# A recommendation tower on eight cores: weight loads placed behind half and whole gathered pairs

**Trace summary.** One profiled execution on the slowest core, in us unless ns is written; L12 is line 12 of the kernel. 1 busy time (PEld: TensorE's weight loads), 2 busy tenths in 40 slices (PEclk: granted clock), 3 DMA queues, 4 the chain that ended last, 5 costly groups with the idle time before them and its releaser, 6 DMA issues.

```text
span 208.7 us, 4097 instructions; the slowest of 8 cores (202.8 to 208.7 us)
## 1 busy us (share of the span) xinstructions
PE 188.9 (90%) x1814; PEld 130.2 (62%) x1814; DVE 130.2 (62%) x147; ACT 13.4 (6%) x32; POOL 65.9 (32%) x73
## 2 busy tenths in 40 slices
PE   7975899777989999069999999999999999999995
PEld 6743566444656766056666766767667777768783
DVE  0335767657658878017689688878767888882010
ACT  2010100000010000000000000000000000000011
POOL 4351446544754431165453643333000000000000
PEclk9998899999999999959999999999999999999999
DMA  5859414441433249934443334951000000000000
GB/s 64 230 127 257 153 21 122 119 106 32 124 119 90 47 126 285 406 135 127 120 122 81 93 96 95 368 214 22 0 3 0 3 0 2 3 0 3 0 0 0
DMA packets 8425, 20.44 MB, mean 98 GB/s; under 512 B 2585, under 2 KB 2730, under 8 KB 8280
## 3 DMA queue, kind: packets, MB, share of 16 engines
q1 hardware_dynamic: 6230, 17.95, 27.1%
q0 software_dynamic: 2176, 2.23, 7.0%
q10 hardware_dynamic: 2, 0.00, 0.0%
HBM read 20.18 MB, written 0.00 MB: 97 GB/s over the span
## 4 chain that ended last, share of the span: by engine, by line
PE 56%; DMA 23%; POOL 13%; issue 6%; ACT 0%; POOLq 0%
PE u L459 31%; DMA nat<-in_tbl,ids_sb 22%; PE z_ps L477 14%; POOL nat L322 13%; PE u L489 6%; PE x_ps L440 2%; PE u L527 1%; PE z_ps L483 1%; DMA ids_sb<-in_ids 1%; PE u L533 1%; ACT h L356 0%; ACT y_row L358 0%; POOLq L314 0%
## 5 line engine op out<-in xcount | busy, mean ns | idle before, releaser
L393 DVE TENSOR_TENSOR prod<-u,q_sb 128x1024 f32<-128x1024 f32 x90 | 105.4, 1219 | 41.1 <-PE u L459 40.9
L459 PE MATMUL u<-q_sb,w_sb 64*128 64x256 f32 x800 | 99.8, 392 | 1.5 <-ACT q_sb L344 1.5
L322 POOL DMA_INDIRECT nat<-in_tbl,ids_sb x68 | 65.3, 961 | 77.3 <-DMA nat<-in_tbl,ids_sb 53.6
L459 PEld LDWEIGHTS u<-q_sb,w_sb 64*128 64x128 f32 x800 | 75.0, 190 | 22.9 <-issue 11.3
L477 PE MATMUL z_ps<-prod,two 128*32 128x256 f32 x720 | 46.4, 382 | 0.0
L477 PEld LDWEIGHTS z_ps<-prod,two 128*32 128x32 f32 x720 | 21.9, 109 | 18.8 <-issue 3.6
L373 DVE TENSOR_SCALAR hot<-hot_ids_sb,hot_rows_sb 125x512 f32<-125x512 int32 x24 | 9.8, 481 | 16.0 <-DMA tab<-in_tbl 14.5
L440 PE MATMUL x_ps<-ident,nat 128*128 128x128 f32 x34 | 7.6, 308 | 12.7 <-DMA nat<-in_tbl,ids_sb 11.9
L344 ACT ACTIVATE q_sb<-x_ps 128x256 f32<-128x256 f32 x20 | 7.7, 385 | 126.1 <-PE x_ps L440 100.8
L440 PEld LDWEIGHTS x_ps<-ident,nat 128*128 128x128 f32 x34 | 3.5, 144 | 18.9 <-issue 12.0
L424 PE MATMUL x_ps<-hot,tab 125*64 125x256 f32 x96 | 12.7, 424 | 2.4 <-DVE hot L373 2.4
(11 more groups left out here) (15 smaller groups left out, 13.9 us busy)
## 6 DMA issues: line engine op xcount, KB each, us to landing
w_sb<-in_w_loads SPq DMA_DIRECT2D x25, 512.0 KB, 4.3
w_sb<-in_w SPq DMA_DIRECT2D x1, 1792.0 KB
tab<-in_tbl SPq DMA_DIRECT2D x6, 240.0 KB
nat<-in_tbl,ids_sb POOLq DMA_INDIRECT x68, 3.3
hot_ids_sb<-in_hot_ids SPq DMA_DIRECT2D x3, 256.0 KB
w_sb<-in_w SPq DMA_DIRECT2D x1, 512.0 KB
tab<-in_tbl SPq DMA_DIRECT2D x6, 10.0 KB
ident<-in_identity SPq DMA_DIRECT2D x1, 64.0 KB, 5.2
```

Source lines behind the costliest of these rows:

```text
L322: nc.gpsimd.indirect_dma_start(out=nat[:, p % NAT_SLOTS, b, f, :], out_offset=None, in_=tables[2 * p + f], in_offset=bass.IndirectOffsetOn ...
L393: nc.vector.tensor_tensor(prod[:, n % PROD_SLOTS, :, j - first, :, :].rearrange("p a h x -> p h a x"), u[:, s, :, :].rearrange("p h (a x) ...
L459: mm = nc.tensor.matmul(u[:, s, h, half * B:half * B + B], w_sb[rows, c % W_SLOTS, at, half, :], q_sb[rows, e // 2, e % 2, :], start=True, ...
```

**Timings so far.**

| what | value |
|---|---|
| time, median of 3 runs | 212.02 us (209.14 to 228.65) |
| the profiled execution's own time | 210.54 us |
| its span on the slowest core (core 0) | 208.7 us |
| spans of the other cores | 202.8 to 207.4 us |
| mean granted clock, cores | 0.975 to 0.984 |
| TensorE matmul busy | 188.9 us, 90% |
| VectorE busy | 130.2 us, 62% |
| GpSimd busy | 65.9 us, 32% |
| the chain that ended last, by engine | PE 56%, DMA 23%, POOL 13%, issue 6% |
| weight load of 512 KB, issue to landing, median | 4.3 us (3.1 to 12.5) |
| gather, issue to landing, median | 3.3 us (2.3 to 7.5) |

**Reference program.**

```
e = stack([tbl_f[ids[:, f]] for f in range(40)], axis=1)     # 2048 x 40 x 64
p, q = e[:, rowidx], e[:, colidx]                            # all 780 pairs i < j
z = einsum('bie,fie,bif->bi', p, param, q)                   # param: 64 x 780 x 64
h = concatenate([z, dense_ctx], axis=1)                      # 796 wide
h = relu(h @ W_top1 + b_top1)                                # 512
h = relu(h @ W_top2 + b_top2)                                # 256
y = h @ W_top3                                               # 1
```

**Patch.** The weight loads 1 to 24 are all issued behind gathers: after the even-numbered gathered pairs one load, after the odd-numbered ones a load when their first half has landed and another when all has. Loads 10 and up still also wait for TensorE to leave their slot. The dense input and the weights of the layers come behind the last load. The gathers of all pairs signal four semaphores, one for each place in the pair, in place of one for each pair; GpSimd keeps two gathers in flight from pair 12 on (before, from pair 13 on).

```diff
@@
-EVEN_FROM = 12
+TWO_FROM = 12
 GATHER_PAIRS = [p for p in range(FIELDS // 2) if p not in HOT_PAIRS]
 SUM_LAG = 3
+
+LOAD_AFTER = [(n, halves) for n in range(len(GATHER_PAIRS)) for halves in ((1, 2) if n % 2 else (2,))]
@@
-def load_position(c):
-
-    return max(W_STEPS * (c - W_SLOTS + 1) + 1, 0)
@@
-        gathered = [sem(f"gathered_{p}") for p in range(EVEN_FROM)]
+        gathered = [sem(f"gathered_{i}") for i in range(2 * BT)]
-        even_gathered = [sem(f"even_gathered_{i}") for i in range(2 * BT)]
@@
+        def wait_gathered(engine, n, halves):
+            engine.wait_ge(gathered[2 * halves - 1], (n + 1) * DMA)
@@ sync engine
-            for c in range(1, W_SLOTS):
-
-                sp.wait_ge(gathered[GATHER_PAIRS[c - 1]], 2 * BT * DMA)
+            for c in range(1, W_LOADS):
+
+                n, halves = LOAD_AFTER[c - 1]
+                wait_gathered(sp, n, halves)
                 if c == 1:
...
                 load_w(c)
-            for j in range(N):
-                for c in range(W_SLOTS, W_LOADS):
-                    if load_position(c) == j:
-                        load_w(c)
-                if j == START[9]:
-                    sp.dma_start(z_t[DENSE_ROW:P, LAST, :], dense_t).then_inc(dense_loaded, DMA)
...
+            sp.dma_start(z_t[DENSE_ROW:P, LAST, :], dense_t).then_inc(dense_loaded, DMA)
...
@@ gpsimd
-                if 0 < n and p <= EVEN_FROM:
-
-                    pool.wait_ge(gathered[GATHER_PAIRS[n - 1]], 2 * BT * DMA)
+                if 0 < n and p < TWO_FROM:
+
+                    for landed in gathered:
+                        pool.wait_ge(landed, n * DMA)
                 for f in range(2):
                     for b in range(BT):
                         col = (2 * p + f) * BT + b
-                        m = col - EVEN_FROM * 2 * BT - 2
-                        if m >= 0:
-
-                            pool.wait_ge(even_gathered[m % 4], (m // 4 + 1) * DMA)
+                        at = f * BT + b
+                        m = 2 * BT * n + at - 2
+                        if p >= TWO_FROM:
+
+                            pool.wait_ge(gathered[m % 4], (m // 4 + 1) * DMA)
...
-                        ).then_inc(even_gathered[(m + 2) % 4] if p >= EVEN_FROM else gathered[p], DMA)
+                        ).then_inc(gathered[at], DMA)
@@ tensor engine, transpose_pair
-                if p < EVEN_FROM:
-                    pe.wait_ge(gathered[p], 2 * BT * DMA)
-                else:
-                    for i in range(2 * BT):
-                        pe.wait_ge(even_gathered[i], (p - EVEN_FROM + 1) * DMA)
+                for i in range(2 * BT):
+                    pe.wait_ge(gathered[i], (GATHER_PAIRS.index(p) + 1) * DMA)
```

More of the change, by code:

```diff
@@ L293, in _ @@
                 load_w(c)
-            for j in range(N):
-                for c in range(W_SLOTS, W_LOADS):
-                    if load_position(c) == j:
-                        load_w(c)
-                if j == START[9]:
-                    sp.dma_start(z_t[DENSE_ROW:P, LAST, :], dense_t).then_inc(dense_loaded, DMA)
[L300 to L304, removed]
+            sp.dma_start(z_t[DENSE_ROW:P, LAST, :], dense_t).then_inc(dense_loaded, DMA)
+            sp.dma_start(w1_sb[:], w1).then_inc(mlp_loaded, DMA)
+            sp.dma_start(w2_sb[:], w2).then_inc(mlp_loaded, DMA)
+            sp.dma_start(w3_sb[:], w3).then_inc(mlp_loaded, DMA)
+            sp.dma_start(b1_sb[:], b1).then_inc(mlp_loaded, DMA)
+            sp.dma_start(b2_sb[:], b2).then_inc(mlp_loaded, DMA)
         @block.gpsimd
```

**Forecast.** Where the change acts, the gathers were taken to bound the kernel. Taking out 8.8 us against 4 us for mid-pair loads gave net about 5 us, from 210.5 to 205.5 us, range 202.5 to 210 us.

**After the run.** The kernel now needs 2.2% more time.

The changed kernel took 215.48 us (213.59 to 215.98, four executions) against 211.2 us for the kernel before (209.14 to 228.65, four executions); the ratio is 1.022, with a 95% interval of 1.0157 to 1.0284. So the changed kernel is slower; whether by more than 2% the interval leaves open. The forecast was 205.5 us, so the time went the other way. Ratios are taken over executions in which neither die ran long at a lowered clock; since the effect found here is itself a difference between dies, medians of all executions are given beside them.

The account below looks back on a forecast made before the run.

Parts of the forecast that it names:

- the burst of weight loads: After step 28, load 9 and some seven others go out behind pair 11, costing TensorE 7.1 us plus 1.7 us.
- four loads in the middle of a pair: In the second, fourth, sixth and eighth gathered pairs, each load meets the last gathers: 1 us each, 4 us lost.
- 8.8 us: At pair 12, removing TensorE's 7.1 us without work and 1.7 us of slow matmuls takes out 8.8 us.
- from the burst to the end TensorE never waits long: After TensorE comes back for pair 12, it never waits long, so the gain there is won at the end.
- The named rival: Mid-pair loads hold their pairs 2 to 3 us, the second more: 10 us, kernel 212 us; no chance of its own.

**Why the prediction was wrong.**

- **That the burst of weight loads cost TensorE a wait of up to 7.1 us and a spell at half clock, and that spreading the loads removes both: right.** On a core of the faster die TensorE was busy for the whole of 75 to 90 us, at a clock of 1.00 and 123 GB/s, where before the DMA engines had moved 393 GB/s with TensorE idle. The median of that die is now 203.3 us; that of the faster die before was 206.4 us.
- **That four loads in the middle of a pair cost about 1 us each, 4 us together: right.** On the faster die GpSimd's idle time behind five pairs, three of them with such a load, was 16.0 us, and 12.8 us with both loads of a pair put behind its last gather: 1.1 us each. With the loads so placed that die ended at 199.9 us in place of 203.3 us, 3.4 us for all four.
- **That 8.8 us were there to be had on the path: wrong, and this begins the miss.** The 7.1 us were the wait of core 0, on the die on which VectorE and ScalarE started on time in that execution; there the longest waits were 3.8 to 7.3 us. On the other die both engines often started 1 to 3 us after TensorE had finished their input, while they stood idle; I call these late starts. They had already made TensorE late, and its longest wait for gathers was 2.6 to 4.4 us: its cores began step 28 at 74.7 to 75.5 us, three of the other four at 70.9 to 72.3 us. Both dies ended together (206.4 and 207.3 us) because both then stood before the same late pair 12. Even without late starts less was won: with the loads spread but none in the middle of a pair, that die ended at 199.9 us, against about 205 us for the kernel before on the same chip.
- **That from the burst to the end TensorE never waits long, so that what is won there is won at the end: this is the step that failed.** It took the gathers for the only thing that could hold the stretch before step 34. The slowest core of the changed kernel waited 7.6 us for VectorE and for "issue" in its contraction, where a core of the other die waited for none of that. ScalarE copied pair 10 at 76.58 us, 4.2 us after TensorE had ended the transposes; VectorE took step 23 5.4 us late. Behind these waits the granted clock was down again: from 79 to 86 us it was 0.51, and 32 summing matmuls took 3.57 us where 1.86 us is usual. Waits and half clock together explain some 11 of the 12.8 us between the slowest core (214.0 us) and the fastest (201.2 us): 8.5 - 1.5 = 7.0 us of waits for VectorE, ScalarE and "issue", and about 4 us of half clock (3.30 against 1.93 us at 55 us, 2.08 against 1.13 and 3.57 against 1.86 us at 80 us). Of these the 1.4 us at 55 us stand behind a wait of 2.1 us for gathers, so that late starts are not shown as their cause.
- **The named rival, mid-pair loads that cost 10 us and a time of 212 us: wrong.** They cost 3.4 us. That its time lies nearer to the measured one than the forecast does is luck.

**The main cause of the outcome is that the change uncovers late starts of VectorE and ScalarE on one die, which the wait behind the burst had hidden.** Two pairs of runs that differ only in how many gathers are in flight show it. With the change's loads, two gathers in flight from the first pair on, in place of four, brought the kernel from 215.5 to 210.0 us (ratios to the kernel before 1.022 and 0.998), and it was the die with late starts that gained, 210.5 to 205.0 us, while the other stayed at 203.3 and 203.6 us. With the loads of before the same edit brought nothing: the kernel with the new gathers and the old loads took 0.997 of the time of the kernel before with four in flight (interval 0.9936 to 1.0005) and 1.014 of it with two (1.0044 to 1.0234). The first of these also shows that the new gathers alone made no difference, so the loads are the part of the change that made it slower. The loads in the middle of a pair add to it: with them moved behind whole pairs the kernel took 209.3 us, with late starts of up to 3.3 us still there, 0.9937 of the kernel before. A second set of executions of the change gave 214.66 against 209.78 us (medians), again with one die at 210 and the other at 202 us.

What stays open is what a late start is. Two things go with it in every trace here. It falls in the stretch of the gathers, never after the last of them has landed, and with two gathers in flight from the start the longest were 2.2 us, with four or more 1.6 to 5.4 us on a core. And the die that has late starts is the one for whose cores the trace holds fewer updates of semaphores: in the changed kernel 1,776 to 1,865 on cores 0 to 3 and 2,449 to 2,461 on cores 4 to 7, in the kernel before 2,448 to 2,469 on the die without late starts and 1,594 to 1,837 on the other; most of those missing are the gathers' own. With the change's loads and two gathers in flight the die with late starts kept 1,941 to 2,196. That speaks for a path of semaphore updates or their records that is crowded by the landings, and not for the DMA engines' load: in the burst, at 99% of them busy but with few gathers in it, core 7 of the kernel before had one late start, of 0.3 us, and its VectorE worked on until 84 us. Nor is it GpSimd's issuing alone, which is the same on both dies. The Trainium skill, page "NOTIFIC — the notification-queue block", section "3. Interfaces", says that backpressure, from a queue that is full in its forensic mode or from an internal FIFO that fills, can stall an engine that produces records. The missing records would go with a crowded path, but no run here shows that this is what held the engines. Why one die has it and not the other was not tried, and neither was an execution that writes no records. It may belong to the chip: the four variants that ran on one chip had it on die 1 in their traces, the two runs on another chip on die 0; more these runs do not show.

**What to carry to other kernels.**

A long wait hides every smaller delay ahead of it: before a change that removes it, look at the same stretch on all cores, of both dies, and count as the gain only what the core with the shortest such wait has. Where ScalarE or VectorE are idle and start later than the end of what they wait for while gathers are in flight, try two in flight in place of four, and measure it: here it brought 5 us where nothing hid the late starts, and the kernel got 1.4% slower than before where a long wait did. When a kernel gets slower, read the spans die by die first: here one die had gained 3.1 us and the other lost 3.2 us.

**What the runs showed of the hardware.**

- On one die in each profiled execution, ScalarE and VectorE started up to 5.4 us after TensorE had finished their input, all of it before the last gather had landed; on the other die none was over 0.25 us late. The longest late start of a core was 2.5 to 3.3 us with four gathers in flight (the kernel before, and the change with its wait for all of pair 11 put back), 1.6 to 5.4 us in the changed kernel with six issued almost in a row, and 0.6 to 2.2 us with two in flight.
- A 512 KB load that started in the middle of four gathers made the last of them land some 1.1 us later (1.4 us in one pair shown above: 3.71 against 2.33 us); with two such loads behind the last gather, GpSimd's wait for it stayed at 2.3 us, and behind the next pair, which they then met, it was 2.3 to 3.4 us. The Trainium skill, page "DMA: Bandwidth & Descriptors", section "Why a DMA increments its semaphore by 16 and not by 1", states that a DMA's semaphore reaches its full count only when the parts of all engines have landed. A gather that waits beside a load fits that, since one late part is enough to hold the pair, but no row here shows the parts.
- On the slowest core the granted clock fell from 1.00 to 0.51 (2.4 to 1.2 GHz) from 79 to 86 us, right after TensorE had waited 2.84 and 1.88 us with a single step of work between. At that clock 32 summing matmuls took 3.57 us, against 1.86 us at 1.00.
